# Last stage of a two-layer kernel: the order of state steps, inverse, join and feed-forward output

## The edit

All of the first half's state steps on TensorE now follow the first quarter of the second half's Y, and the products Y, ZY and W are issued in quarters of four systems with state steps between them. On VectorE the columns of the inverse and its turn come first, then the 16 additions of the state, the join and the query norm. The feed-forward's output products move into the second half's chain of state steps (`FFN_OUT` gives how many follow each step) and go to two banks, with one residual addition for each. GpSimd adds the residual input and the bias first, and VectorE adds the product to that. ScalarE's sigmoid steps of the queries stand before the hidden activations, and the copies of the map to the lower rows are split off (`maps_copied`). The semaphores `ffn_out` and `acc2_ready` are doubled to match.

```diff
-        def ffn_bank(s):
-            return 5
+        def ffn_bank(x):
+            return 3 - x
...
+        FFN_OUT = {4: 2, 5: 2, 7: 2, 8: 1, 9: 2, 10: 1, 11: 2, 12: 1, 13: 2, 14: 1}
...
             def residual_bias(s, p):
-                g.wait_ge(S("acc_ready"), count("acc_ready", s))
                 g.wait_ge(S("bias_ready"), count("bias_ready", s))
-                tt(acc[:, p, :, :], acc[:, p, :, :], sq[:, p, :, :], ALU.add, "acc2_ready")
+                tt(acc[:, p, :, :], X[:, s * CH:(s + 1) * CH, :], sq[:, p, :, :], ALU.add, "acc_ready")
...
                 f_keys(1, (1,))
+                b_first(1, 1)
                 b_maps(0)
-                b_first(1, 1)
                 f_decay(1, 1)
                 f_sigmoids(1, 6, 3)
                 l_values()
+                f_sigmoids(1, 9, 3)
                 f_hidden(1, range(FT))
                 act.preload_act_table_set(EXP_LN_TABLE)
-                f_sigmoids(1, 9, 3)
                 b_inverse(1)
                 b_join(1, (0,))
                 l_squares(0)
                 b_join(1, (1,))
                 l_query_logs()
                 l_spread((0,))
+                l_spread((1,))
                 f_keys(1, (0,))
-                l_spread((1,))
                 spread(1, Px[:, :, :], Pc_of(1), "Px_ready", "Pc_ready")
...
-            def b_ffn_out(s, g):
-                wait(1, "h3_ready")
-                for t in range(FT):
-                    ins = pe.matmul(bank(ffn_bank(s))[:, g * P:(g + 1) * P], hT[:, t, g * P:(g + 1) * P], w2T[:, t, :],
+            def b_ffn_out(s, these):
+                for g, t in these:
+                    ins = pe.matmul(bank(ffn_bank(g // 2))[:, g % 2 * P:(g % 2 + 1) * P], hT[:, t, g * P:(g + 1) * P], w2T[:, t, :],
                                     start=(t == 0), stop=(t == FT - 1))
-                if g == CH - 1:
-                    ins.then_inc(S("ffn_out"), 1)
+                    if g % 2 and t == FT - 1:
+                        ins.then_inc(S(f"ffn_out{g // 2}"), 1)
...
-                    wait_small(s, "qT_ready", "acc_ready")
+                    wait_small(s, "qT_ready", "h3_ready")
...
-            def systems(at, lhs, rhs, x):
-                for i in range(x * GH // 2, (x + 1) * GH // 2):
+            def systems(at, lhs, rhs, x, quarters=(0, 1)):
+                for i in range(x * GH // 2 + quarters[0] * GH // 4, x * GH // 2 + (quarters[-1] + 1) * GH // 4):
                     ins = system(at, lhs, rhs, i)
...
+            def quarter_y(x, quarter):
+                wait(1, "Bx_ready", "Z_ready")
+                ins = systems(x, Bx[:, :, :], Zc[:, 0, :, :], x, (quarter,))
+                if quarter:
+                    ins.then_inc(S(f"Y{'ab'[x]}_done"), 1)
+
+
+            def quarter_zy(x, quarter):
+                wait(1, "Tx_ready", f"Y{'ab'[x]}_ready")
+                ins = systems(2 + x, Tx[:, :, :], Yc[:, :, :], x, (quarter,))
+                if quarter:
+                    ins.then_inc(S(f"ZY{'ab'[x]}_done"), 1)
+
+
+            def quarter_w(x, quarter):
+                wait(1, "Rv_ready", f"Tx{'ab'[x]}_ready", f"Tx{'ab'[x]}_spread")
+                ins = systems(x, Tx[:, :, :], Rv[:, 1, :, :], x, (quarter,))
+                if quarter:
+                    ins.then_inc(S(f"W{'ab'[x]}_done"), 1)
...
-                l_conv(2, (0, 1))
                 b_ab(0, 0)
-                l_conv(2, (2, 3))
+                l_conv(2)
                 f_decay(1)
+                l_conv(0, (0, 1))
+                f_tokens(1, (2,))
+                l_conv(0, (2, 3))
+                f_hidden(1, 0)
+                f_hidden(1, 1)
+                f_hidden(1, 2)
+                f_hidden(1, 3)
+                quarter_y(0, 0)
                 b_state(0, 0)
-                l_conv(0, (0,))
+                quarter_y(0, 1)
                 b_state(0, 1)
-                l_conv(0, (1,))
+                quarter_y(1, 0)
                 b_state(0, 2)
-                l_conv(0, (2,))
+                quarter_y(1, 1)
                 b_state(0, 3)
-                f_tokens(1, (2,))
-                l_conv(0, (3,))
+                f_tokens(1, (0,))
                 b_state(0, 4)
-                f_hidden(1, 0)
+                quarter_zy(0, 0)
                 b_state(0, 5)
-                f_hidden(1, 1)
+                quarter_zy(0, 1)
                 b_state(0, 6)
-                f_hidden(1, 2)
+                quarter_zy(1, 0)
                 b_state(0, 7)
-                f_hidden(1, 3)
+                quarter_zy(1, 1)
                 b_state(0, 8)
-                b_ffn_out(1, 0)
                 b_state(0, 9)
-                b_ffn_out(1, 1)
+                quarter_w(0, 0)
                 b_state(0, 10)
-                b_ffn_out(1, 2)
+                quarter_w(0, 1)
                 b_state(0, 11)
-                b_ffn_out(1, 3)
-                b_y(1, (0,))
+                quarter_w(1, 0)
                 b_state(0, 12)
-                f_tokens(1, (0,))
-                b_y(1, (1,))
+                f_keys(1, (0,))
                 b_state(0, 13)
-                b_zy(1, (0,))
+                quarter_w(1, 1)
                 b_state(0, 14)
-                b_zy(1, (1,))
                 b_state(0, 15)
-                f_keys(1, (0,))
-                b_w(1, 1, (0,))
                 f_kk(1, range(H1), 1)
-                b_w(1, 1, (1,))
                 b_ab(1, 1)
                 b_pw(1, range(GH // 2))
+                wait(1, "h3_ready")
+                products = iter([(g, t) for g in range(CH) for t in range(FT)])
                 for n in range(CH * NB - 1):
                     b_state(1, n)
+                    b_ffn_out(1, [next(products) for _ in range(FFN_OUT.get(n, 0))])
...
-            def b_residual(s, p):
-                wait(s, "ffn_out")
-                v.tensor_tensor(acc[:, p, :, :], XS[:, s, :, :], bank(ffn_bank(s)).rearrange("p (g d) -> p g d", g=CH), ALU.add).then_inc(S("acc_ready"), 1)
+            def b_residual(s, p, x):
+                wait(s, f"ffn_out{x}", "acc_ready")
+                tiles = slice(2 * x, 2 * x + 2)
+                v.tensor_tensor(acc[:, p, tiles, :], acc[:, p, tiles, :], bank(ffn_bank(x))[:, 0:2 * D].rearrange("p (g d) -> p g d", g=2),
+                                ALU.add).then_inc(S(f"acc2_ready{x}"), 1)
...
+            def maps_copied(s):
                 v.wait_ge(S("back_zero"), 5)
                 wait(s, "Ac_ready")
                 for h in range(H1 // 2, H1):
...
-                wait(s, "acc2_ready")
+                wait(s, "acc2_ready1")
...
             b_maps(0, 0)
-            solve_columns(1, (6,))
             l_clamp(2)
-            solve_columns(1, (7,))
-            b_state(0, (0,))
-            solve_columns(1, (8,))
-            b_state(0, (1,))
-            solve_columns(1, (9,))
-            b_state(0, (2,))
-            solve_columns(1, (10,))
-            b_state(0, (3,))
+            solve_columns(1, (6, 7, 8, 9))
             f_silu(1, (2,))
-            solve_columns(1, (11,))
+            solve_columns(1, (10, 11, 12))
             l_clamp(0)
-            b_state(0, (4,))
-            b_state(0, (5,))
-            solve_columns(1, (12,))
+            solve_columns(1, (13, 14, 15))
+            solve_turn(1)
+            maps_copied(0)
+            f_silu(1, (0,))
+            b_state(0, (0, 1, 2, 3, 4, 5))
+            l_query_sums()
             b_state(0, (6,))
-            solve_columns(1, (13,))
-            b_state(0, (7,))
-            solve_columns(1, (14,))
-            b_state(0, (8,))
-            solve_columns(1, (15,))
-            b_state(0, (9, 10))
-            solve_turn(1)
-            f_silu(1, (0,))
-            b_state(0, (11,))
-            b_residual(1, 1)
-            b_state(0, (12,))
-            l_query_sums()
-            b_state(0, (13,))
+            b_join(1, (0,))
+            b_state(0, (7, 8, 9))
+            b_join(1, (1,))
+            b_state(0, (10,))
             l_query_norm()
-            b_state(0, (14,))
-            b_join(1, (0,))
-            b_state(0, (15,))
-            b_join(1, (1,))
+            b_state(0, (11, 12))
             f_gam_t(1)
             b_w(1, (0,))
+            b_state(0, (13, 14, 15))
+            b_w(1, (1,))
             l_query_kk()
-            b_w(1, (1,))
             b_maps(1, 1)
+            maps_copied(1)
             b_pw(1, 1, (0,))
             b_state(1, (0, 1, 2, 3, 4))
             b_pw(1, 1, (1,))
-            b_state(1, (5, 6, 7, 8, 9, 10, 11, 12))
+            b_state(1, (5, 6, 7, 8, 9, 10))
+            b_residual(1, 1, 0)
+            b_state(1, (11, 12))
             b_read(0)
             b_state(1, (13, 14))
             b_read_sums(0)
             b_read(1)
+            b_residual(1, 1, 1)
```

(4 more changed lines are left out.)

## What the kernel has to compute

```python
def step(state, inp):                      # 4 heads of 32, over the sequence
    qt, kt, vt, at, bt, ot = inp
    old = einsum('bhvk,bhk->bhv', state, kt)
    erase = einsum('bhv,bhk->bhvk', old, kt)
    write = einsum('bhv,bhk->bhvk', vt, kt)
    state = a4 * (state - b4 * erase) + b4 * write
    read = einsum('bhvk,bhk->bhv', state, qt)
    out = ot * (_rmsnorm(read) @ W_out + b_out) * ramp
    return (state, out)
...
h = gelu(einsum('bsd,hd->bsh', x, bw1) + b1, approximate=False)
ffn = einsum('bsh,dh->bsd', h, bw2) + b2
x = x + attn + ffn
```

## Baseline

| | |
|---|---|
| time, median of 3 | 304.19 us (303.65 to 321.26) |
| the profiled execution | 304.53 us, span 302.7 us on its slowest core (core 6) |
| spans of the other cores | 298.7 to 300.3 us |
| busy share of the span | TensorE 84%, weight load 59%, VectorE 62%, ScalarE 47%, GpSimd 21% |
| chain that ended last | TensorE 65%, VectorE 18%, ScalarE 10%, issue 5% |
| granted clock, mean of core 6 | 0.957 |

### Profiler output for the unedited kernel

The page is one execution under the profiler, slowest core; times in us unless marked ns, Lnnn a source line. Parts: engine busy times, 40 slices in busy tenths (PEclk is TensorE's granted clock), DMA queues, the critical chain, the costliest instruction groups (busy, mean ns, idle before and its releaser), DMA issues.

```text
span 302.7 us, 6580 instructions; the slowest of 8 cores (298.7 to 302.7 us)
## 1 busy us (share of the span) xinstructions
PE 255.7 (84%) x2597; PEld 178.9 (59%) x2597; DVE 188.2 (62%) x454; ACT 141.1 (47%) x325; POOL 65.0 (21%) x69
## 2 busy tenths in 40 slices
PE   0499779989897899899899999987985798998764
PEld 0335447456455566576567767665874454998653
DVE  3615487684753666697765669977464685574444
ACT  2223363645635456657445555546352076744311
POOL 1300030001496000466203000040024000440600
PEclk9999799999999999999999999999999599999955
DMA  4856000000000000000000000000000000000001
GB/s 105 206 64 177 33 3 0 0 2 0 2 0 2 0 4 0 2 0 2 0 2 3 3 0 3 0 2 2 0 0 2 2 3 0 2 0 4 3 2 35
DMA packets 9694, 5.10 MB, mean 17 GB/s; under 512 B 5184, under 2 KB 9152, under 8 KB 9664
## 3 DMA queue, kind: packets, MB, share of 16 engines
q1 hardware_dynamic: 9664, 4.68, 6.8%
HBM read 4.42 MB, written 0.26 MB: 15 GB/s over the span
## 4 chain that ended last, share of the span: by engine, by line
PE 65%; DVE 18%; ACT 10%; issue 5%; DMA 1%; POOL 0%; SPq 0%; DVEq 0%; ACTq 0%
PE ps_all L1595 10%; PE ps_all L1615 10%; PE ps_all L1578 8%; PE ps_all L1175 6%; PE ps_all L1341 5%; PE ps_all L1228 3%; PE ps_all L1417 3%; ACT PT L1030 3%; PE ps_all L1646 2%; ACT Pbuf L1039 2%; PE ps_all L1127 2%; PE ps_all L1602 2%; PE ps_all L1630 1%; PE ps_all L1330 1%; DVE nb L2212 1%
## 5 line engine op out<-in xcount | busy, mean ns | idle before, releaser
L2212 DVE TENSOR_REDUCE nb<-ps_all 128x1 f32<-128x128 f32 (+7 forms) x64 | 45.3, 751 | 22.0 <-PE ps_all L1602 21.8
L1030 ACT ACTIVATE PT<-ps_all 128x384 f32<-128x384 f32 (+3 forms) x48 | 21.9, 489 | 57.3 <-PE ps_all L1578 57.3
L1039 ACT ACTIVATE Pbuf<-ps_all,nb 128x128 f32<-128x128 f32 (+7 forms) x64 | 46.8, 742 | 1.7 <-DVE nb L2212 1.6
L1615 PE MATMUL ps_all<-PT,V 128*64 128x128 f32 x576 | 38.5, 277 | 10.7 <-ACT PT L1030 10.4
L1578 PE MATMUL ps_all<-ident,Pbuf 128*128 128x128 f32 x288 | 44.1, 280 | 2.1 <-DVE PT L2096 1.1
L1615 PEld LDWEIGHTS ps_all<-PT,V 128*64 128x64 f32 x576 | 31.4, 136 | 18.4 <-issue 17.4
L2096 DVE COPY PT<-ps_all 128x384 f32<-128x384 f32 (+3 forms) x48 | 25.2, 552 | 25.7 <-PE ps_all L1578 25.4
L1595 PE MATMUL ps_all<-K,Qp 64*128 64x512 f32 (+3 forms) x192 | 39.6, 517 | 0.1
L1578 PEld LDWEIGHTS ps_all<-ident,Pbuf 128*128 128x128 f32 x288 | 31.2, 141 | 8.2 <-issue 5.6
L1595 PEld LDWEIGHTS ps_all<-K,Qp 64*128 64x128 f32 x192 | 15.9, 185 | 14.5 <-issue 13.3
L1417 PEld LDWEIGHTS ps_all<-St,Qp 128*128 128x128 f32 x62 | 11.0, 215 | 8.4 <-DVE St L2043 5.6
(11 more groups left out here) (259 smaller groups left out, 460.5 us busy)
## 6 DMA issues: line engine op xcount, KB each, us to landing
taps<-taps_dram SPq DMA_DIRECT2D x1, 768.0 KB, 4.3
X<-in_L_attn_tokens_dram SPq DMA_DIRECT2D x2, 256.0 KB, 3.2
hT<-in_L_ffn_w_dram SPq DMA_DIRECT2D x2, 256.0 KB, 5.5
Tt<-unit_dram SPq DMA_DIRECT2D x2, 256.0 KB, 8.3
kqT<-in_L_attn_wv_dram SPq DMA_DIRECT2D x1, 256.0 KB, 4.2
wq_sb<-in_L_attn_wq_dram SPq DMA_DIRECT2D x1, 256.0 KB, 5.1
wk_sb<-in_L_attn_wk_dram SPq DMA_DIRECT2D x1, 256.0 KB, 6.1
wo_sb<-in_L_attn_wo_dram SPq DMA_DIRECT2D x1, 256.0 KB, 6.5
```

Source lines behind the costliest of these rows:

```text
L1030: act.activation(turned_weights(p, 1)[:, first * P:last * P], turn_bank(part)[:, 0:(last - first) * P], ACT.Copy).then_inc(S("PTb_copied"), 1)
L1039: act.activation(weights_of(p, hh)[:, 0:W], heads_banks(p, hh)[:, 0:W], ACT.Exp, bias=nb[:, u:u + 1], accum_out=rs[:, u:u + 1]).then_inc(S ...
L1615: ins = pe.matmul(bank(5)[64 * hh:64 * hh + 64, pair * P:(pair + 1) * P], V[:, j, (2 * pair + hh) * E:(2 * pair + hh + 1) * E], turned_wei ...
L2212: v.tensor_reduce(nb[:, u:u + 1], heads_banks(p, hh)[:, 0:W], AX.X, ALU.max, negate=True).then_inc(S("max_ready"), 1)
```

## Timing with the edit

The edit cost 2.3% of the run time.

The changed kernel takes 311.11 us, the median of 4 runs (309.38 to 313.87), where the kernel before takes 304.13 us: a ratio of 1.023, with a 95% interval of 1.016 to 1.030. It is slower; whether by more than 2% the interval leaves open. In some executions the cores of one die run at a lower granted clock and take longer, and the ratios leave these out. The profiled execution took 309.38 us, and the spans of its cores are 303.6 to 307.6 us.

The account below looks back on a forecast made before the run. TensorE mostly waits in turn with VectorE and ScalarE, with ScalarE becoming the limit; AB about 3.3 us earlier, some 0.5 us in the tail and about 0.4 us from the split residual, in all -3.4 of 304.2: 300.8 us, range 297.6 to 304.4.

Parts of the forecast that it names:

- VectorE has its result perhaps 8 us earlier: Second half's inverse: with state steps and feed-forward output taken from ahead of it, VectorE finishes perhaps 8 us earlier.
- The spread ends, and ZY starts, about 5 us earlier: After the inverse: ScalarE's spread of it ends, and the first ZY product starts, about 5 us earlier.
- ScalarE would be the limit: Ahead of ZY: sigmoids (1.96 us) precede the hidden activations; table load (1.28 us) and spread (2.55 us) still follow.
- The way from ZY to AB: From 10.2 us: some eleven state steps instead of three add 1.6 us, VectorE stalls perhaps 1 us, W's copy -0.9 us.
- the last copy of W would be hidden: Between ZY and AB: the last copy of W hides behind the products of the keys, -0.9 us.
- AB comes about 3.3 us earlier: Second half's AB products: they come about 3.3 us earlier, after part of ZY's gain is given back.
- The chain pays for its products with a higher clock: Second chain: 4.5 us of output products fill TensorE's gaps, and the clock held up longer pays for them.
- The tail: End of the kernel: some 0.5 us gained from the clock, and about 0.4 us more from the split residual.
- The rival I named: Second chain: clock falls to half, products cost 9 us; with stalls in the join 307 us; no separate chance given.
- that rival together with stalls and no earlier AB: Whole kernel: half clock in the second chain, stalls and no earlier AB give 311 us; slower by over 2%, chance 0.04.

## Looking back

### Why the prediction was wrong

The kernel took 311.1 us where 300.8 was forecast, with a range up to 304.4. Measured from the product of keys and decays, ahead of which the order of work is unchanged, its last output came 5.1 us later instead of 3.4 us earlier. The main cause is where the second half's key-query product went. It now stands behind all 16 state steps, and its 128 small records (64 products) run straight into the 128 of AB. TensorE then stops for 1.6 to 1.9 us in the middle of AB, for nothing that a semaphore shows, and soon runs at half clock. From AB's start to the first addition of the second chain there were 8.03 us instead of 4.75, which is 3.3 us. With this product left out (and Px, the query-key factors of the product behind AB, made from the decays alone) that stretch was 4.76 us again, the kernel took 305.4 us, and its last output came 4.3 us earlier by the same measure. The second cause, nearly as large, is ScalarE's new order, with the query sigmoids and a table load ahead of the hidden activations: with that alone undone (and the VectorE operation that needs the sigmoids moved to suit) the kernel took 306.5 us, and its last output came 3.0 us earlier.

Point by point:

- **"VectorE has its result perhaps 8 us earlier"**: 5.2 us (24.19 to 18.97 us after the product of keys and decays). Right in kind.
- **"The spread ends, and ZY starts, about 5 us earlier"** failed: the spread ended 1.4 us later (27.6 to 29.0 us after that product) and ZY came 0.7 us earlier. That ScalarE would be the limit was right, but I counted only its operations and took their start to move. It did not: the clamp ahead of the sigmoids began 0.3 us later than before. Behind it came the sigmoids and the table load, and TensorE waited 3.1 us for the first hidden activation. Its granted clock was 0.79 over 254 to 262 us on core 4, and the next two hidden products took 3.66 us there instead of 1.88. With the sigmoids put back, Y came 3.6 us and ZY 2.3 us earlier.
- **The way from ZY to AB**, foreseen as 10.2 us plus 1.7 net, 11.9 us: it was 13.0 us (10.4 before). I had counted three state steps there in the kernel before; it has two. That the last copy of W would be hidden was right; but the key-query product, with the last state steps in single file ahead of it, now stood between the end of W and AB, 2.7 us instead of 0.9.
- **"AB comes about 3.3 us earlier", and nothing lost behind it**, is where these misses meet the largest one. AB began 1.8 us later (40.7 to 42.5 us). I had treated everything from there to the chain as unchanged, a term of nothing without a reason, and it cost 3.3 us: AB took 4.0 us instead of 1.5, and the first 16 PW records (PW is the product with Px behind AB) 3.2 to 3.7 us instead of 2.0.
- **The chain pays for its products with a higher clock**: right. With 4.5 us of output products in it the second chain took 10.9 us in both kernels; the granted clock over it went from 0.79 to 0.96 on core 4. Moved there alone, in the kernel before, the output made the time 305.1 us, no different. The tail gained 0.2 us.
- **The rival I named**, a clock at half in the second chain, did not happen. The clock fell in two other places: behind the wait ahead of Y, and at AB. The 311 us that I had named for that rival together with stalls and no earlier AB was met by coincidence: it came from the stop at AB and from ScalarE's order, which I had not priced.

What the misplaced product costs and what can be had back differ, as the product has to run somewhere. Moving it ahead of the last quarters of W took the stop away, but gave only 1.3 us, because W and its copy then ended later, and the first 16 PW records still took 3.0 to 3.3 us. With both mended (sigmoids back, keys and their product ahead of the last quarters of W) and everything computed, the kernel took 304.9 us, 1.002 of the kernel before (0.998 to 1.006), and 4.3 of the 5.1 us were back. What the change set out to use, an inverse that comes 5 us earlier, still won nothing: ZY then came 2.9 us earlier than in the kernel before, but AB 1.1 us later, as 11 state steps now lie between them where there were two.

Making Px from the decays while the product still ran gave nothing (last output 69.0 us against 68.8), though Px was ready 4.6 us before it was used; so the path through Px is off the end as long as the gap lasts.

The times differ by 7.0 us, the eight cores' median of the last stage by 5.1. Much of the rest is how far the slowest core falls behind: in the four runs the slowest span was 1.5, 5.4, 3.3 and 7.0 us above the median of the eight, with a granted clock of 0.933 on the slowest core in the second and the fourth, while that median stayed at 304.8 to 306.1 us. In 19 runs of the kernel before on another occasion the slowest core was typically 1.8 us above. Why it falls further behind here is open, and the times of the experiments, being from other hours, hold this share too; so the gains are better read from the last output than from the times.

What also stays open is what the stop is. That TensorE lacked instructions in it is the likeliest reading, not a shown one. On all eight cores a transfer of 16 KB on the instruction queue begins 0.7 us before the stop (near 278.2 us on core 4), and TensorE goes on 1.2 to 1.6 us after its end. In the kernel before such a transfer begins 0.1 to 0.2 us before the end of the same key-query product, wide products of W follow, and nothing stops. The Trainium skill (Runtime: NRT & Kernel Launch, Instruction fetch mechanics) says that instructions come in blocks of 16 KB, 256 instructions each, and that crossing from one to the next is mostly hidden. The size agrees with the trace (21 transfers, 0.34 MB, on the page of the kernel before); if the stop is such a crossing, it was not hidden behind 128 loads and 128 matmul records in 1.3 us, where it took 1.9 us.

### What to carry to other kernels

Before moving work earlier, follow what it feeds through every engine in order, and ask where the operations go that it pushes back: here a 1.3 us product landed behind a chain and ahead of 128 more small records, and the stretch from there to the next chain took 3.3 us more. Keep long series of very small matmuls apart with wider ones between them. Fill the gaps of a serial chain with independent products: in this chain they were free, because they kept the clock up. And don't put a table load and unrelated activations ahead of the one that TensorE waits for.

### What the runs showed of the hardware

- Two series of 128 small matmul records (0.01 us each) in a row stopped TensorE for 1.5 to 2.2 us within the second one, in the second half of all three kernels that had them so, on all eight cores. With wider work between them, or with the first left out, there was no stop there (four experiments, and the kernel before). It is not the only way to such a stop: near the end of the second half's first key product, which has no such series behind it in the kernel before, TensorE also stood 2.2 to 2.5 us for nothing shown on seven of eight cores. After the change, where an AB follows it at once, that AB had a stop of 1.7 to 2.2 us on every core as well.
- Behind a wait of 3.1 us TensorE ran the next products at 1.2 GHz, on core 4 for 3.7 us and at twice their time. The Trainium skill (TensorE: Matmul & The Clock Gate, HAM oscillation) tells of waits that leave the next work to start at half rate; the trace agrees (3.66 us against 1.88 for the same four records).
- A stop is not needed for the clock to fall: with the key-query product moved ahead of the last quarters of W there was none in AB, only a wait of 0.97 us ahead of it, and the first 16 PW records still took 3.0 to 3.3 us instead of 2.0 on every core.
- A serial chain of 15 small steps held 4.5 us of other products at no cost: 10.9 us with and without them, 0.96 of the clock with them and 0.79 without (core 4).
